# Key and value projections of a decoder layer: context channels stacked in 32-row blocks, output weight centred, slots as counts

### Which function is being tuned?

```python
kv = context @ Wkv                       # context: 64 x 120 x 96, Wkv: 96 x 2048
k, v = jnp.split(kv, 2, axis=-1)
...
out = out.transpose(0, 2, 1, 3).reshape(b, -1, INNER)
out = out @ Wout                         # 1024 x 128
return layer_norm(out, g_out)            # (out - mean) * rsqrt(var + eps) * g_out
...
pos_f = jnp.take_along_axis(pos, flat_e[:, None], axis=1)[:, 0]   # count of a token within its expert
keep = pos_f < cap
```

### Which lines change?

The 96 context channels are three blocks of 32 rows. A stacked main operand holds blocks 0, 1, 2 and block 1 again, 128 rows: for the weight, the last 32 rows carry the low part of block 1, so that one pass computes high by high and the low by high of block 1. The low by high of blocks 0 and 2 is a pass over 64 rows; it lies twice in the partitions (rows 0 to 63 and 64 to 127), and two such passes for two banks follow one another. The high by low pass stays as it was. The columns of the output weight are made free of their mean once, in group 0, so that the layer norm behind it needs no mean: VectorE scales by the gain, ScalarE squares and sums (between the first exponential of a step and its copy of the weighted values), GpSimd takes the root. Slots are kept as counts that begin at the expert's first slot. The expert weights `w1_all` share memory with early weights and are loaded behind the last projection.

```diff
+RB = 32
+BLOCK_ORDERS = (0, 1, 2, 1), (0, 2, 0, 2)
...
-        ctxT = sb("ctxT", [C, GB, S2])
-        ctxT_hi, ctxT_lo = sb("ctxT_hi", [C, GB, S2], F32R), sb("ctxT_lo", [C, GB, S2], F32R)
+        ctxT = sb("ctxT", [128, 2, GB, S2])
+        ctxT_hi, ctxT_lo = sb("ctxT_hi", [128, 2, GB, S2], F32R), sb("ctxT_lo", [C, GB, S2], F32R)
...
-                pool.tensor_tensor(ctxT_lo[:], ctxT[:], ctxT_hi[:].bitcast(F32), ALU.subtract).then_inc(s["ctxT_split"], 1)
+                pool.tensor_tensor(ctxT_lo[:], ctxT[0:C, 0], ctxT_hi[0:C, 0].bitcast(F32), ALU.subtract).then_inc(s["ctxT_split"], 1)
...
+            def keys_main(g, i, bank):
+
+                free(g, i, bank)
+                at, to = slice(2 * E * i, 2 * E * (i + 1)), bank(i)[:, 0:GB * S2]
+                mm(to, wk_main[:, at], ctxT_hi[:, 0].rearrange("p b j -> p (b j)"), start=True, stop=False)
+                mm(to, wk_main[0:C, at], ctxT_lo[:].rearrange("p b j -> p (b j)"), start=False, stop=False)
+
+            def keys_rest(i, bank):
+
+                rows = slice(64 * (i % 2), 64 * (i % 2 + 1))
+                mm(bank(i)[:, 0:GB * S2], wk_rest[rows, 2 * E * i:2 * E * (i + 1)],
+                   ctxT_hi[rows, 1].rearrange("p b j -> p (b j)"), start=False, stop=True).then_inc(s["a_done"], 1)
...
                     if i < HP:
-                        at = slice(2 * E * i, 2 * E * (i + 1))
-                        mm3(bank(i)[:, 0:GB * S2], (wk_hi[:, at], wk_lo[:, at]),
-                            (ctxT_hi[:].rearrange("p b j -> p (b j)"),
-                             ctxT_lo[:].rearrange("p b j -> p (b j)"))).then_inc(s["a_done"], 1)
+                        keys_main(g, i, bank)
+                        if i % 2 == 1:
+                            keys_rest(i - 1, bank)
+                            keys_rest(i, bank)
...
                         for j in range(2):
-                            last = mm3(ps_v[:S2, j, :], (ctxT_hi[:, k, :], ctxT_lo[:, k, :]),
-                                       (wv_hi[:, BANK * j:BANK * (j + 1)], wv_lo[:, BANK * j:BANK * (j + 1)]))
+                            mm(ps_v[:S2, j, :], ctxT_hi[:, 0, k, :], wv_main[:, BANK * j:BANK * (j + 1)], start=True, stop=False)
+                            mm(ps_v[:S2, j, :], ctxT_lo[:, k, :], wv_main[0:C, BANK * j:BANK * (j + 1)], start=False, stop=False)
+                        for j in range(2):
+                            rows = slice(64 * j, 64 * (j + 1))
+                            last = mm(ps_v[:S2, j, :], ctxT_hi[rows, 1, k, :], wv_rest[rows, BANK * j:BANK * (j + 1)],
+                                      start=False, stop=True)
                         last.then_inc(s["v_done"], 1)
...
-            def out_stats(g, k):
+            def centre_wout():
+
+                dve.wait_ge(s["wout_in"], 16)
+                chain.link(v.tensor_reduce(wmean[:], wout_sb[:], AX_X, ALU.add))
+                chain.link(v.tensor_scalar(wmean[:], wmean[:], -1.0 / D, None, ALU.mult))
+                v.tensor_tensor(wout_sb[:], wout_sb[:], wmean[:].unsqueeze(2).broadcast_to([128, H * E // 128, D]),
+                                ALU.add).then_inc(s["wout_set"], 1)
+
+            def out_scale(g, k):
 
                 dve.wait_ge(s["wout_done"], GB * g + (k - 1))
-                chain.link(v.bn_stats(st_o[:], ps_w[:, W, 0:D]))
-                alone(dve)
-                v.bn_aggr(mv_o[:], st_o[:]).then_inc(s["out_var"], 1)
-                dve.wait_ge(s["out_var"], GB * g + (k - 1))
-                v.scalar_tensor_tensor(centred[:], ps_w[:, W, 0:D], mv_o[:, 0:1], g_out_bc[:], ALU.subtract,
-                                       ALU.mult).then_inc(s["out_centred"], 1)
+                v.tensor_tensor(scaled[:], ps_w[:, W, 0:D], g_out_bc[:], ALU.mult).then_inc(s["out_scaled"], 1)
...
+            def square_out(n):
+
+                act.wait_ge(s["out_scaled"], n)
+                wait(act, s["out_rstd"], n - 1)
+                nc.scalar.activation(squares[:], ps_w[:, W, 0:D], ACT.Square, accum_out=sq_o[:]).then_inc(s["out_var"], 1)
...
-                chain.link(v.tensor_scalar(gate[:, 0, of], ex[:, of], 1.0, None, ALU.add))
-                chain.link(v.tensor_tensor(at[:, :, of], oh[:, :, of], pos[:, of].unsqueeze(1).broadcast_to([T, 2, n, X]), ALU.mult))
-                chain.link(v.reciprocal(gate[:, 0, of], gate[:, 0, of]))
-                chain.link(v.tensor_reduce(place[:, :, of], at[:, :, of], AX_X, ALU.add))
-                chain.link(v.tensor_tensor(gate[:, 1, of], ex[:, of], gate[:, 0, of], ALU.mult))
...
+                chain.link(v.tensor_scalar(gate[:, of], ex[:, of], 1.0, None, ALU.add))
+                chain.link(v.tensor_tensor(over[:, of], pos[:, of], limit[:].unsqueeze(1).broadcast_to([T, n, X]), ALU.is_ge))
+                v.reciprocal(rows[:, 0, of, D + 1], gate[:, of])
+                chain.link(v.scalar_tensor_tensor(pos[:, of], over[:, of], float(SKIP), pos[:, of], ALU.mult, ALU.add))
...
-DVE_LINKS = 50
+DVE_LINKS = 43
```

More of the change, by code:

```diff
@@ L62 @@
 TRING = 4
-assert CAP % SG == 0 and GPX % 2 == 1 and SKIP > TOKENS * K2
+assert C == 3 * RB and CAP % SG == 0 and GPX % 2 == 1 and SKIP > TOKENS * K2
 class Chain:
@@ L94, in wait, with decoder @@
         eng.wait_ge(sem, value)
-def decoder(nc, x, xT_in, ctxT_in, mask, wqT_s, wkT_s, wv_s, g_norm, null_kv, wq_c, wkv, wout, g_out, wgT_in, w1, w2, out):
+def decoder(nc, x, xT_in, ctxT_in, mask, wqT_s, wkT_s, wv_s, g_norm, null_kv, wq_c, wk4, wv4, wout, g_out, wgT_in, w1, w2, out):
     with ExitStack() as stack:
@@ L172, in decoder @@
         OT = sb("OT", [128, 8, T])
-        st_o, mv_o, rs_o, lne_o = sb("st_o", [T, 6]), sb("mv_o", [T, 2]), sb("rs_o", [T, 1]), sb("lne_o", [T, 1])
-        centred = sb("centred", [T, D])
+        st_o, sq_o, rs_o, lne_o = sb("st_o", [T, 6]), sb("sq_o", [T, 1]), sb("rs_o", [T, 1]), sb("lne_o", [T, 1])
+        squares, wmean = sb("squares", [T, D]), sb("wmean", [128, H * E // 128])
+        scaled = sb("scaled", [T, D])
         r2, mv2, rs2, lne2 = sb("r2", [T, GB, D]), sb("mv2", [T, GB, 2]), sb("rs2", [T, GB]), sb("lne2", [T, GB])
@@ L186, in decoder @@
         picked = sb("picked", [T, GB, X], BF16)
[L187 to L191, removed]
+        dlt, ex, gate = sb("dlt", [T, GB]), sb("ex", [T, GB]), sb("gate", [T, GB])
+        pos, taken, limit = sb("pos", [T, GB, X]), sb("taken", [T, X]), sb("limit", [T, X])
+        at, over = sb("at", [T, 2, GB, X]), sb("over", [T, GB, X])
+        place = sb("place", [T, 2, GB])
         slot, slot_last = sb("slot", [T, 2, GB], I32), sb("slot_last", [T, 2, GB], I32)
-        result_row = sb("result_row", [T, 2, GB])
         s = {}
         for name in """self_in small_in causal_set wq_in wk_in wv_in wout_in ffn_in mask_in ident_set unused_set rows_set token_no zero_set consts setup_qk setup_done
-                       mask_set mask_lower null_set wq_scaled wq_his wq_split wk_his wk_split wv_split ctx_hi_set sel_set
+                       mask_set mask_lower null_set wq_scaled wq_his wq_split wk_rest_in wk_main_cast wk_main_set wk_rest_cast wk_rest_set wv_cast wv_set ctx_hi_set sel_set
                        x_in xT_in ctx_in xs_filled ys_filled x2_saved scattered
@@ L213, in eb @@
                 return early.enter_context(nc.sbuf_tensor(name, shape, dt))
+            wq_hi, wq_lo = eb("wq_hi", [D, H * E], F32R), eb("wq_lo", [D, H * E], F32R)
+            wk_main, wk_rest = eb("wk_main", [128, H * E], F32R), eb("wk_rest", [128, H * E], F32R)
             wqT_a, wkT_a = eb("wqT_a", [D, D]), eb("wkT_a", [D, D])
-            wq_f, wk_f, wv_f = eb("wq_f", [D, H * E]), eb("wk_f", [C, H * E]), eb("wv_f", [C, H * E])
+            wq_f, wk_f, wv_f = eb("wq_f", [D, H * E]), eb("wk_f", [128, 2, H * E]), eb("wv_f", [128, 2, H * E])
+        w1_all = sb("w1_all", [D, X, 2 * FI])
         xgT_hi, xgT_lo = sb("xgT_hi", [D, SG], F32R), sb("xgT_lo", [D, SG], F32R)
@@ L311, in _ @@
             sp.dma_start(wv_self[:], wv_s).then_inc(s["self_in"], 16)
[L312 to L313 removed]
+            sp.dma_start(ctxT[:].rearrange("p r b j -> p (r b j)"), ctxT_in[0].rearrange("p r n -> p (r n)")).then_inc(s["ctx_in"], 16)
+            sp.dma_start(wk_f[:, 0, :], wk4[:, 0, :]).then_inc(s["wk_in"], 16)
             sp.dma_start(g_col[:], g_norm.rearrange("(d o) -> d o", o=1)).then_inc(s["wq_in"], 16)
             sp.dma_start(wq_f[:], wq_c).then_inc(s["wq_in"], 16)
+            sp.dma_start(wk_f[:, 1, :], wk4[:, 1, :]).then_inc(s["wk_rest_in"], 16)
             sp.dma_start(x_raw[:], x[0:GB].rearrange("b t d -> t b d")).then_inc(s["x_in"], 16)
@@ L340, in flat_of, with ctx_of @@
                 return part.rearrange("o p n -> (o p) n")
+            def ctx_of(i):
+                part = ctxT_in[i:i + 1] if isinstance(i, int) else ctxT_in[bass.ds(i, 1)]
+                return part.rearrange("o p r n -> (o p) r n")
             def load_xT(g):
@@ L384, in _ @@
             group(NG - 2)
+            sp.wait_ge(s["a_done"], H * NG)
```

(131 more changed lines are left out.)

17 lines of the change are left out of this document (6 added, 11 removed).

### Where does the old version spend its time?

The page is one execution under the profiler, slowest core; times in us unless marked ns, Lnnn a source line. Parts: engine busy times, 40 slices in busy tenths (PEclk is TensorE's granted clock), DMA queues, the critical chain, the costliest instruction groups (busy, mean ns, idle before and its releaser), DMA issues.

```text
span 1257.8 us, 28612 instructions
## 1 busy us (share of the span) xinstructions
PE 1160.7 (92%) x9880; PEld 980.6 (78%) x9880; DVE 951.2 (76%) x2200; ACT 714.5 (57%) x1134; POOL 734.5 (58%) x818
## 2 busy tenths in 40 slices
PE   6999999999999999999999999999998899999910
PEld 4888888888888888888888888888875588887810
DVE  3768787878778787878787877878786277776747
ACT  4666666666666666666666666666653133333316
POOL 5344475647464565647474646556566277777756
PEclk8999999999999999999999999999998899999965
DMA  7560210101010000101010101000001223332348
GB/s 250 215 182 26 74 42 13 42 15 35 17 31 25 23 29 18 38 10 44 17 35 13 35 17 31 25 23 21 5 22 37 64 88 102 91 90 79 95 139 278
DMA packets 62187, 76.62 MB, mean 61 GB/s; under 512 B 8538, under 2 KB 44387, under 8 KB 62144
## 3 DMA queue, kind: packets, MB, share of 16 engines
q1 hardware_dynamic: 52928, 59.06, 15.3%
q0 software_dynamic: 9216, 17.01, 4.1%
HBM read 35.73 MB, written 42.39 MB: 62 GB/s over the span
## 4 chain that ended last, share of the span: by engine, by line
PE 69%; DVE 13%; issue 8%; POOL 5%; DMA 3%; ACT 2%; DVEq 0%; POOLq 0%; ACTq 0%; SPq 0%
PE ps_work L1323 9%; PE ps_turned L1207 8%; PE ps_values L1309 8%; PE ps_scores L1295 6%; PE ps_values L1211 4%; PE ps_work L1211 3%; POOL result_rows L624 3%; PE ps_values L1213 3%; PE ps_values L1212 3%; PE ps_scores L1552 3%; PE ps_work L1213 3%; PE ps_work L1212 3%; PE ps_turned L1211 2%; PE ps_scores L1290 2%; PE ps_turned L1212 2%
## 5 line engine op out<-in xcount | busy, mean ns | idle before, releaser
L528 POOL TENSOR_TENSOR P<-P,rec 128x968 f32<-128x968 f32 x128 | 230.9, 1804 | 172.8 <-DVE rec L958 171.8
L946 DVE TENSOR_REDUCE top<-ps_scores 128x8 f32<-128x968 f32 x128 | 147.7, 1154 | 77.0 <-PE ps_scores L1295 73.7
L624 POOL DMA_INDIRECT result_rows<-kT,qT x160 | 157.3, 983 | 74.8 <-issue 47.6
L700 ACT ACTIVATE P<-shifted,rn 128x968 f32<-128x968 f32 x128 | 140.8, 1100 | 84.8 <-DVE shifted L949 84.5
L534 POOL DMA_INDIRECT routed_rows<-routed,slot x120 | 124.5, 1038 | 88.7 <-DVE slot L1005 55.3
L956 DVE TENSOR_REDUCE total<-P 128x8 f32<-128x968 f32 x128 | 147.9, 1156 | 28.9 <-ACT P L700 25.4
L949 DVE TENSOR_TENSOR shifted<-ps_scores,top 128x968 f32<-128x968 f32 x128 | 149.3, 1166 | 5.5
L1309 PE MATMUL ps_values<-PT,V 121*64 121x128 f32 x2048 | 143.4, 280 | 5.0 <-ACT PT L652 4.7
L1207 PE MATMUL ps_turned<-ident,P 128*121 128x128 f32 x1024 | 143.8, 283 | 1.9 <-POOL P L528 1.8
L652 ACT ACTIVATE PT<-ps_turned 121x1024 f32<-121x1024 f32 x128 | 130.3, 1018 | 19.8 <-PE ps_turned L1207 16.3
L1207 PEld LDWEIGHTS ps_turned<-ident,P 128*121 128x121 f32 x1024 | 121.6, 183 | 22.5 <-issue 18.3
(11 more groups left out here) (235 smaller groups left out, 2425.4 us busy)
## 6 DMA issues: line engine op xcount, KB each, us to landing
routed_rows<-unused SPq DMA_DIRECT2D x20, 524.0 KB, 6.6
qT<-routed_rows SPq DMA_DIRECT2D x40, 262.0 KB, 2.7
qT<-result_rows SPq DMA_DIRECT2D x16, 512.0 KB, 4.6
xT<-in_xT_dram SPq DMA_DIRECT2D x16, 256.0 KB, 2.6
x_raw<-in_x_dram SPq DMA_DIRECT2D x16, 256.0 KB, 2.7
result_rows<-zeros SPq DMA_DIRECT2D x8, 512.0 KB, 6.7
result_rows<-x SPq DMA_DIRECT2D x16, 256.0 KB, 2.3
out_dram<-P SPq DMA_DIRECT2D x16, 256.0 KB, 3.7
```

Source lines behind the costliest of these rows:

```text
L528: pool.tensor_tensor(part, part, rec[half][:].unsqueeze(2).broadcast_to([T, HH, KEYS]), ALU.mult).then_inc(s["probs_normed"], 1)
L624: pool.indirect_dma_start(out=ys_d, out_offset=bass.IndirectOffsetOnAxis(ap=xg[u % RING][:, r, D:D + 1].bitcast(I32), axis=0), in_=yg[u % ...
L700: nc.scalar.activation(P[k % 2][:, HH * half:HH * (half + 1), :].rearrange("p h j -> p (h j)"), shifted[half][:].rearrange("p b h j -> p ( ...
L946: chain.link(v.tensor_reduce(top[:], scores, AX_X, ALU.max))
```

### How fast was the old version?

| what | before |
|---|---|
| median of 3 runs (lowest to highest) | 1260.67 us (1258.01 to 1261.43) |
| the profiled execution: its own time, its span | 1259.79 us, 1257.8 us |
| TensorE (PE) busy, share of the span | 1160.7 us, 92% |
| VectorE (DVE) busy | 951.2 us, 76% |
| ScalarE (ACT) busy | 714.5 us, 57% |
| GpSimd (POOL) busy | 734.5 us, 58% |
| chain that ended last, by engine | PE 69%, DVE 13%, issue 8%, POOL 5%, DMA 3%, ACT 2% |
| ScalarE exponential of 128x128 with a sum: operation, read of the sum | 390 ns, 190 ns (mean) |
| GpSimd cast of the context, 96x480 | 574 ns (mean) |

### What was predicted before the run?

TensorE was taken to bound the groups. Saving 1.8 us a group, less key-copy delays and 0.2 us for switches, left 1.2 us, 19 to 20 us over sixteen; with start loss and tail gain, 1240 us, range 1229 to 1254.

### Did it help?

The edit cost 1.4% of the run time.

The kernel after takes 1276.78 us (median of 4 runs, 1274.01 to 1280.27) against 1259.34 us before (median of 4 runs): a ratio of 1.0143, 95% interval 1.0124 to 1.0161. It is slower by 1.4%, clear of the noise. The profiled execution has a span of 1274.4 us, before 1257.8 us.

A forecast was written before the change was run, and what follows sets the result against it.

The forecast's parts named there:

- TensorE bounds the groups, and a pass removed there shortens them: Sixteen groups: TensorE busy 113.40 us of a 114 us stretch taken as two groups, so removing passes should shorten each group.
- The two 64-row passes of a pair overlap: Value and key projections: two 64-row passes cost one pass, inferred from two mask passes both gone after 0.22 us.
- A pair saves 0.23 us in the values and 0.22 us in the keys, 1.8 us a group: Value and key projections: four savings of 0.23 us and four of 0.22 us per group, 28.8 us in all.
- The full-to-half switches cost 0.2 us a group: TensorE in the groups: changing between full-height and 64-row passes may cost a little, taken as 0.2 us a group.
- The strongest way to the other side: every switch drains the array and nothing is saved, about 1264 us: TensorE pairs: no overlap or draining switches save nothing, square and longer start remain; about 1264 us, chance of slower 0.07.
- ScalarE's copies of the keys come in bunches and hold the fourth query bank, so that about 0.4 us a group are lost: Key projection: late, bunched copies delay the fourth query bank, so keys realise about 0.5 us of their 0.88 us.
- The square adds 0.58 us per context to ScalarE, off the path: Layer norm: the square moved to ScalarE adds about 0.58 us per context, but ScalarE has waits to spare.
- The start loses 1 to 2 us, the tail returns 1 us: Start: more weight loads and centring cost about 1 to 2 us; tail: shorter slot arithmetic returns about 1 us.

### Why was the prediction wrong?

The main cause: this kernel is bound by TensorE, every change between full-height passes (96 or 128 rows) and 64-row passes costs TensorE about 0.2 us, and the change put a pair of 64-row passes into full-height runs eight times a group. In the keys, the three steps around such a pair take 1.05 us where 0.66 us would stream: 0.39 us for two changes of height, against 0.22 us for the pass that the pair saves. A group of 4 sequences takes 59.48 us where it took 58.12 us. With the same passes run at full height a group took 58.34 us and the kernel 1260.14 us instead of 1276.78 us, so the changes of height cost more than the eight passes per group that the pairs save.

- *TensorE bounds the groups, and a pass removed there shortens them.* Right in its first half. TensorE is busy 99% of the group stretch before and after, and the 6 us that the change took from VectorE in 114 us did not shorten the groups. But time is not the number of passes: the same 114 us hold 27 matmuls fewer, at the same number per group. The group itself was read a little short: 114 us is the length of the stretch and not of two groups, which take 116.2 us.
- *The two 64-row passes of a pair overlap.* Right. With one pass of each pair left out the kernel took 1278.65 us, no less than with both.
- *A pair saves 0.23 us in the values and 0.22 us in the keys, 1.8 us a group.* Right as what is streamed. One 64-row step takes the place of two full passes, four times in the values and four times in the keys.
- *The full-to-half switches cost 0.2 us a group.* This is the step that failed: the term was guessed without a row behind it, and it is the price of one switch, not of a group. By the timeline 15 switches in a group stand in no gap that was there already: two in each of the four value projections, two at each of three key pairs, and one at the first key pair, whose way back meets passes behind which the kernel before had lost 0.1 us as well (the weighted values, 64 output columns each). 15 x 0.2 = 3.0 us against 1.8 us saved is 1.2 us lost per group. The full-height run gives the same by another way: it streams the 1.8 us again and yet takes 1.14 us less a group, so the switches cost about 2.9 us a group. Measured from the first output projection to the first expert pass, the kernel takes 18.8 us longer (56.07 to 1007.30 us against 54.77 to 987.16 us). The passes that add the mask to the scores, and that served as evidence for the overlap because two were gone in 0.22 us, are followed by the scores, which are 64-row passes themselves: they show the overlap of a pair and never the way back to full height.
- *The strongest way to the other side: every switch drains the array and nothing is saved, about 1264 us.* That switches cost time was named, and their price was not: it took the two switches of a pair to cost what the pair saves, and they cost almost twice that (0.39 us against 0.22 us).
- *ScalarE's copies of the keys come in bunches and hold the fourth query bank, so that about 0.4 us a group are lost.* Too large. One query pass in a group starts 0.33 us instead of 0.23 us after the one before it: 0.1 us. With all passes at full height and the copies in the same bunches, the whole group was only 0.22 us longer than before the change.
- *The square adds 0.58 us per context to ScalarE, off the path.* Right that it is off the path, and smaller than said: 0.28 us for the operation and 0.20 us for reading the sum (medians).
- *The start loses 1 to 2 us, the tail returns 1 us.* The first output projection starts 1.3 us later. From the first filler pass (a pass whose result nobody uses, issued while TensorE would wait) to the first expert pass it was 31.2 us before and 31.5 us after; in the three other kernels with the same tail it was 29.3 to 30.0 us, so the tail did return 1 to 2 us there, and the one trace of the kernel after does not show it. No run takes the slot arithmetic by itself. Another gain was not forecast: the change also adds six filler passes in front of the first expert pass, which the account of the change does not name, and the granted clock was 1.00 behind them where it had been 0.60.

The clock at the start of the experts, engine by engine, first the kernel before, then the kernel after (stretch, length, busy time of TensorE, weight load, VectorE, ScalarE, GpSimd, granted clock, DMA):

```profile
985.00:993.50 8.50, 6.96 (x20) 5.09 (x20) 1.53 (x2) 1.62 (x2) 0.00 (x0) 0.60 0.29 99
```

```profile
1005.00:1011.00 6.00, 5.39 (x26) 3.65 (x26) 1.35 (x2) 1.85 (x3) 0.00 (x0) 1.00 0.44 149
```

Before, TensorE waited 1.07 us for the first rows and 1.50 us for their low part with only four transposes between. The granted clock was 0.60 in this stretch, most of it at 1.2 of 2.4 GHz: the twelve passes of the first tile stood 0.43 us apart and took 5.26 us. After, with a first wait of 0.67 us and fillers in the second gap, it was 1.00 and they took 2.84 us. With a first wait as long as before (1.11 us) and the same six fillers, the kernel with the value pair first had a granted clock of 1.00 there too. These 2.4 us are most of what the kernel after gains behind the first expert pass (267.1 us to the end of the span, 270.6 us before).

### What carries over to other kernels?

Count a 64-row pair as one pass plus the changes of height around it that stand in no gap: here a change cost 0.2 us and a saved pass of 480 or 512 columns gave 0.22 us, so a pair in the middle of full passes loses. A pair directly behind other 64-row work gains: with the value pair moved behind the scores, that step took 4.04 us where it took 4.40 us with the pair at the end and 4.25 us before the change. Behind the wait for a copy (4.40 against 4.44 us before the change) and behind the logits (4.31 against 4.25 us) such a pair came out about even. Where passes of different height must be mixed, order them by height; moving the value pair to the front in all four steps gave back 12 of the 18 us without taking a pass away. An example that is to price a switch has to contain the switch on both sides.

### What did the runs show that was not expected?

- The price of a change of height is about the same whether one or two 64-row passes stand between (0.40 and 0.41 us to the next full pass), and weight loads are not begun ahead across it: they start with their own pass, where within a full run they start with the pass before. The Trainium skill says in TensorE: Matmul & The Clock Gate, Part 3: Packing small matmuls, that loads are pulled ahead of running matmuls where row groups do not conflict or the background buffer takes them; inside full runs this trace agrees (0.22 us ahead), across a change of height it shows none.
- A change between 96 and 128 rows costs nothing: full passes over 96 and 128 rows alternate 0.22 us apart.
- A pair that other 64-row passes follow does not pay the way back to full height. Here the mask passes follow a value pair (start us, duration us, kernel after):

```profile
37.45 0.49 PE L1438 MATMUL ps_values<-wv_rest,ctxT_hi 64*120 64x512 f32 x2
37.78 0.38 PE L1338 MATMUL ps_scores<-mask_b,sel 64*128 64x484 bf16 x2
```

Here 0.33 us lie between the starts, not 0.41 to 0.43 us as in front of a full pass, and the passes that follow are 0.38 us long, not 0.49 us. So staying at 64 rows saves about 0.1 us in front of the next pass and about 0.1 us behind its start.

What stays open: why a change costs 0.2 us, and how much of it is the load that is not begun ahead. No run here takes that load away and leaves the change.
